# Graph attention: the leaky slope made from the masked scores, by a single-source VectorE step and an addition on POOL

**Profile.** How to read it: one execution, slowest core, us unless ns; L and a number is a source line. 1 busy time by engine, 2 the same in 40 slices (tenths; PEclk the granted TensorE clock), 3 DMA queues, 4 the chain that set the end, 5 groups by cost and what they waited for, 6 DMA issues and landing times. The chain is left out here.

```text
span 250.3 us, 5106 instructions; the slowest of 8 cores (242.0 to 250.3 us)
## 1 busy us (share of the span) xinstructions
PE 206.4 (82%) x1787; PEld 134.8 (54%) x1787; DVE 190.0 (76%) x588; ACT 153.4 (61%) x303; POOL 35.8 (14%) x45
## 2 busy tenths in 40 slices
PE   1609894799599999999999889888999999877781
PEld 0305552456266756765597757533776676434441
DVE  2563891979539994899433995799999989899995
ACT  2402693579467985698354644255479981488970
POOL 4000020000016030140001041340002003210021
PEclk9955899599859999999999999999999999999998
DMA  6967667069940000000000000000000000000001
GB/s 130 164 160 187 137 66 104 23 160 191 230 188 4 0 3 0 0 3 5 0 0 3 3 0 0 0 4 0 0 3 0 5 0 3 21 10 1 13 0 42
DMA packets 7815, 11.65 MB, mean 47 GB/s; under 512 B 752, under 2 KB 6512, under 8 KB 7408
## 3 DMA queue, kind: packets, MB, share of 16 engines
q1 hardware_dynamic: 5680, 9.25, 15.1%
q0 software_dynamic: 2112, 2.10, 6.7%
HBM read 11.35 MB, written 2.10 MB: 54 GB/s over the span
## 5 line engine op out<-in xcount | busy, mean ns | idle before, releaser
L676 PE MATMUL tr_ps<-ident,probs 128*128 128x128 f32 x416 | 65.8, 287 | 7.0 <-ACT probs L921 5.7
L926 ACT ACTIVATE probsT<-tr_ps 128x512 f32<-128x512 f32 x90 | 52.4, 599 | 23.8 <-PE tr_ps L676 23.4
L676 PEld LDWEIGHTS tr_ps<-ident,probs 128*128 128x128 f32 x416 | 48.2, 145 | 25.3 <-ACT probs L921 13.0
L917 ACT ACTIVATE probs<-masked,negmax 128x512 f32<-128x512 f32 x64 | 43.4, 718 | 7.9 <-DVE negmax L1096 7.8
L921 ACT ACTIVATE probs<-masked,negmax 128x512 f32<-128x512 f32 x40 | 29.1, 734 | 6.8 <-DVE negmax L1096 6.7
L1096 DVE CUSTOM_DVE_ANT_0 masked<-scores_ps,bias 128x512 f32<-128x512 f32 x43 | 28.8, 686 | 2.2 <-PE scores_ps L716 2.0
L1079 DVE SCALAR_TENSOR_TENSOR leaky<-stack,s_c 128x512 f32<-128x512 f32 x32 | 24.6, 781 | 0.2
L689 PE MATMUL acc_ps<-probsT,V 128*32 128x128 f32 x512 | 23.8, 291 | 0.8 <-ACT probsT L926 0.6
L780 PE MATMUL work_ps<-stack,y_parts 128*128 128x512 bf16 x96 | 23.2, 379 | 1.2 <-ACT y_parts L946 1.0
L1096 DVE CUSTOM_DVE_ANT_0 masked<-leaky,adj_s 128x512 f32<-128x512 f32 x32 | 21.7, 689 | 1.2
L594 POOL TENSOR_TENSOR rstd<-vare,half_neg 128x4 f32<-128x4 f32 x8 | 10.3, 1288 | 81.0 <-DVE vare L1128 81.0
(11 more groups left out here) (166 smaller groups left out, 319.6 us busy)
## 6 DMA issues: line engine op xcount, KB each, us to landing
parts_d<-scratch SPq DMA_DIRECT2D x4, 384.0 KB, 3.9
rest_s<-rest_w_in SPq DMA_DIRECT2D x1, 1474.0 KB, 14.7
stack<-parts_d SPq DMA_DIRECT2D x10, 128.0 KB, 6.1
adj_s<-adj_in POOLq DMA_DIRECT2D x2, 512.0 KB, 9.9
adjT_s<-adjT_in POOLq DMA_DIRECT2D x2, 512.0 KB, 12.2
stack<-parts_d SPq DMA_DIRECT2D x4, 256.0 KB, 9.2
stack<-parts_d SPq DMA_DIRECT2D x4, 192.0 KB, 4.8
stack<-parts_d SPq DMA_DIRECT2D x2, 384.0 KB, 6.7
```

The costliest lines, as they stand in the source:

```text
L676: ins = nc.tensor.transpose(tr[t % 2][:, c * P:(c + 1) * P], probs[:, t % DEEP, c * P:(c + 1) * P], ident[:])
L917: nc.scalar.activation(probs[:, t % DEEP, :], masked[:, t % DEEP, :], ACT.Exp, bias=negmax[:, t:t + 1], scale=-1.0).then_inc(exp_done, 1)
L926: nc.scalar.activation(probsT[:, t % TURNED_DEEP], chunks(tr[t % 2]), ACT.Copy).then_inc(evac_act, 1)
```

**Old kernel.**

- time, median of 3: 252.2 us (251.41 to 253.43)
- the profiled execution: its span, slowest core: 250.3 us (cores 242.0 to 250.3)
- PE busy: 206.4 us (82%)
- DVE busy: 190.0 us (76%)
- ACT busy: 153.4 us (61%)
- POOL busy: 35.8 us (14%)
- granted TensorE clock, median of each die: 0.956 and 0.955

**Computes.**

```python
l_src = jnp.einsum('bihc,hc->bih', h, a_src)
l_dst = jnp.einsum('bjhc,hc->bjh', h, a_dst)
logits = jax.nn.leaky_relu(l_src[:, :, None, :] + l_dst[:, None, :, :], ALPHA)   # ALPHA = 0.2
logits = jnp.where(adj_matrix[..., None] == 1, logits, NEG_INF)
probs = jax.nn.softmax(logits, axis=2)
out = jnp.einsum('bijh,bjhc->bihc', probs, h)
```

**Patch.** With y the masked value 0.2-scaled and negated, and s the source score scaled by 0.2, the slope becomes y + 4 min(y, s). The mask now comes first, straight from the bank of the target scores in layer 2 and from a copy in layer 3. Then a single-source step on DVE (`bend`) makes 4 min(y, s) in a ring of 3 tiles, and an addition on POOL (`add`) puts it onto the masked tile in place. Both take the row's minimum along in column 512, so that the exponential's bias passes through the slope too; rows are padded to 516 columns. ACT no longer writes the scaled rows: 8 copies of targets are left of 18. The planner's costs, priorities and limits are set anew, for every stage of both graphs, and so the order of all planned work can differ.

```diff
-LEAKY_DEEP = 3
...
-        targets = add("targets2_out", b, 0, add("targets", b, 0, y1T_out), ("rel", b, 3 * R - 1) if b else None)
+        targets = add("targets", b, 0, y1T_out)
...
-            leaky = add("leaky", b, tile, targets, scores, leaky)
-            mask = add("mask", b, tile, leaky, ("masks", b, 0))
-            evac = add("evac", b, tile, add("turn", b, tile, add("exp", b, tile, mask)))
+            mask = add("mask", b, tile, targets, ("masks", b, 0), mask)
+            evac = add("evac", b, tile, add("turn", b, tile, add("exp", b, tile, add("add", b, tile, add("bend", b, tile, mask, scores)))))
...
-            targets = add("targets_out", b, 1 + h, add("targets", b, 1 + h, y2T_out, targets, mask))
+            targets = add("targets_out", b, 1 + h, add("targets", b, 1 + h, y2T_out, targets, mask),
+                          ("rel", b, 3 * R - 1) if b else None)
...
-                leaky = add("leaky", b, tile, ("targets_out", b, 1 + h), scores, leaky)
-                mask = add("mask", b, tile, leaky)
-                four.append(add("evac", b, tile, add("turn", b, tile, add("exp", b, tile, mask))))
+                mask = add("mask", b, tile, ("targets_out", b, 1 + h), mask)
+                leaky = add("add", b, tile, add("bend", b, tile, mask, scores))
+                four.append(add("evac", b, tile, add("turn", b, tile, add("exp", b, tile, leaky))))
...
-    "sum": -22, "rel_masks": -14, "exp": -31, "mask": 9, "ctx_out": 21, "leaky": 7, "rel": -3, "s3_out": -41,
...
+    "add": 214.5, "add 0": 159.5, "add 1": 337, "bend": 38.5, "bend 0": 121.5, "bend 1": 69, "bias0": -404.5,
+    "bias0 0": 281.5, "bias0 1": 110.5, "block_norm": -380, "block_norm 0": -5, "block_norm 1": 376.5,
...
-HASTE = 24.3
-SLACK = 0.095
+HASTE = 68
+SLACK = 0.14
...
-        masked, probs = sb("masked", [P, DEEP, N]), sb("probs", [P, DEEP, N])
+        masked, probs, bends = sb("masked", [P, DEEP, N + 4]), sb("probs", [P, DEEP, N]), sb("bends", [P, BENT_DEEP, N + 4])
...
+            def add_step(_b, t):
+                slot = masked[:, t % DEEP, 0:N + 2]
+                pool.wait_ge(bent, t - TILES0 + 1)
+                nc.gpsimd.tensor_tensor(slot, slot, bends[:, t % BENT_DEEP, 0:N + 2], ALU.add).then_inc(sloped, 1)
...
-                act.wait_ge(masked_done, t + 1)
                 if t >= DEEP:
                     act.wait_ge(turned, t - DEEP + 1)
                 tile = TILES[t]
                 if tile[0] == 0:
-                    nc.scalar.activation(probs[:, t % DEEP, :], masked[:, t % DEEP, :], ACT.Exp, bias=negmax[:, t:t + 1],
+                    act.wait_ge(masked_done, t + 1)
+                    nc.scalar.activation(probs[:, t % DEEP, :], masked[:, t % DEEP, 0:N], ACT.Exp, bias=negmax[:, t:t + 1],
                                          scale=-1.0).then_inc(exp_done, 1)
                 else:
+                    act.wait_ge(sloped, t - TILES0 + 1)
                     col = den_column(tile)
-                    nc.scalar.activation(probs[:, t % DEEP, :], masked[:, t % DEEP, :], ACT.Exp, bias=negmax[:, t:t + 1],
-                                         scale=-1.0, accum_out=den[tile[1]][:, col:col + 1]).then_inc(exp_done, 1)
+                    nc.scalar.activation(probs[:, t % DEEP, :], masked[:, t % DEEP, 0:N], ACT.Exp,
+                                         bias=masked[:, t % DEEP, N:N + 1], scale=-1.0, accum_out=den[tile[1]][:, col:col + 1]).then_inc(exp_done, 1)
...
-            def targets2_out_step(b, n):
-                act.wait_ge(targets_done[b], 1)
-                act.wait_ge(masked_done, TILES0)
-                if b:
-                    act.wait_ge(*made(b, f"rel{R - 1}"))
-                nc.scalar.activation(targets[b][:, 0, 1, :], target_banks[b][:], ACT.Copy, scale=ALPHA)\
-                    .then_inc(targets_out[b], 1)
             def targets_out_step(b, n):
                 act.wait_ge(targets_done[b], n + 1)
-                act.wait_ge(masked_done, NUMBER[2, b, 0, C - 1] + 1)
-                nc.scalar.activation(targets[b][:, n - 1, 0, :], target_banks[b][:], ACT.Copy)
-                nc.scalar.activation(targets[b][:, n - 1, 1, :], target_banks[b][:], ACT.Copy, scale=ALPHA)\
-                    .then_inc(targets_out[b], 1)
+                if n == 1:
+                    act.wait_ge(masked_done, NUMBER[2, b, 0, C - 1] + 1)
+                    if b:
+                        act.wait_ge(*made(b, f"rel{R - 1}"))
+                nc.scalar.activation(targets[b][:, n - 1, :], target_banks[b][:], ACT.Copy).then_inc(targets_out[b], 1)
...
+            nc.vector.memset(masked[:, :, N:N + 4], 0.0).then_inc(masked_cleared, 1)
...
-            leaky_at = {}
-            def leaky_step(b, t):
+            def mask_step(b, t):
                 layer, _b, h, c = TILES[t]
-                n = h if layer == 2 else 1 + h
-                direct = target_banks[b][:] if layer == 2 else targets[b][:, h, 0, :]
-                lower = targets[b][:, 0 if layer == 2 else h, 1, :]
-                dve.wait_ge(targets_out[b], n + 1)
-                dve.wait_ge(masked_done, t - LEAKY_DEEP + 1)
-                link(nc.vector.scalar_tensor_tensor(leaky[:, t % LEAKY_DEEP, :], direct, s_c[b][:, c, n:n + 1], lower,
-                                                    ALU.add, ALU.max))
-                leaky_at[t] = chain[0]
-            def mask_step(b, t):
-                layer, _b, _h, c = TILES[t]
+                least = masked[:, t % DEEP, N:N + 1]
                 if layer == 0:
                     dve.wait_ge(scores_done, t + 1)
                     dve.wait_ge(dve_chain, bias0_at[b, c])
-                    src, bias = scores0[t % len(scores0)][:], bias0[b]
+                    src, bias, scale, least = scores0[t % len(scores0)][:], bias0[b], -1.0, negmax[:, t:t + 1]
+                elif layer == 2:
+                    dve.wait_ge(masks_ready[b], 1)
+                    dve.wait_ge(targets_done[b], 1)
+                    src, bias, scale = target_banks[b][:], bias2[b], -ALPHA
                 else:
-                    dve.wait_ge(masks_ready[b], 1 if layer == 2 else 2)
-                    dve.wait_ge(dve_chain, leaky_at[t])
-                    src, bias = leaky[:, t % LEAKY_DEEP, :], (bias2 if layer == 2 else bias3)[b]
+                    dve.wait_ge(masks_ready[b], 2)
+                    dve.wait_ge(targets_out[b], h + 1)
+                    src, bias, scale = targets[b][:, h, :], bias3[b], -ALPHA
                 if t >= DEEP:
                     dve.wait_ge(exp_done, t - DEEP + 1)
-                nc.vector.tensor_tensor_reduce(out=masked[:, t % DEEP, :], in0=src, in1=bias[:, c, :], scale=-1.0,
-                                               scalar=BIG, op0=ALU.add, op1=ALU.min, accum_out=negmax[:, t:t + 1])\
+                nc.vector.tensor_tensor_reduce(out=masked[:, t % DEEP, 0:N], in0=src, in1=bias[:, c, :], scale=scale,
+                                               scalar=BIG, op0=ALU.add, op1=ALU.min, accum_out=least)\
                     .then_inc(masked_done, 1)
+            def bend_step(b, t):
+                layer, _b, h, c = TILES[t]
+                n = h if layer == 2 else 1 + h
+                dve.wait_ge(*(gat_taken(b, "s2") if layer == 2 else gat_taken(b, "s3")))
+                dve.wait_ge(masked_cleared, 1)
+                dve.wait_ge(masked_done, t + 1)
+                if t >= TILES0 + BENT_DEEP:
+                    dve.wait_ge(sloped, t - TILES0 - BENT_DEEP + 1)
+                nc.vector.tensor_scalar(bends[:, t % BENT_DEEP, 0:N + 2], masked[:, t % DEEP, 0:N + 2],
+                                        s_c[b][:, c, n:n + 1], 1 / ALPHA - 1, ALU.min, ALU.mult).then_inc(bent, 1)
...
-                nc.vector.tensor_scalar(s_c[b][:, :, 0], ps[:, 0:C], 1 - ALPHA, None, ALU.mult).then_inc(gat_out[b], 1)
+                nc.vector.tensor_scalar(s_c[b][:, :, 0], ps[:, 0:C], ALPHA, None, ALU.mult).then_inc(gat_out[b], 1)
```

More of the change, by code:

```diff
@@ L54 @@
 TILES0 = BATCH * T0
-ALL_TILES = BATCH * (T0 + T2 + T3)
 DEEP = 4
+BENT_DEEP = 3
 TURNED_DEEP = 12
-LEAKY_DEEP = 3
 GAT = ["y1T", "s2", "wh", "y2T", "s3", "h3"]
@@ L68 @@
 COSTS = {
-    "score": {TENSOR: 0.22}, "turn": {TENSOR: 0.45}, "sum": {TENSOR: 0.3}, "ctx": {TENSOR: 0.45}, "ctxT": {TENSOR: 0.45},
+    "score": {TENSOR: 0.22}, "turn": {TENSOR: 0.46}, "sum": {TENSOR: 0.28}, "ctx": {TENSOR: 0.45}, "ctxT": {TENSOR: 0.45},
     "wo": {TENSOR: 0.9}, "x1T": {TENSOR: 0.45}, "up": {TENSOR: 0.9}, "down": {TENSOR: 0.88}, "rel": {TENSOR: 0.9},
-    "relout": {TENSOR: 0.88}, "y1T": {TENSOR: 0.45}, "s2": {TENSOR: 0.75}, "targets": {TENSOR: 0.9}, "wh": {TENSOR: 0.9},
-    "sum2": {TENSOR: 0.9}, "y2T": {TENSOR: 0.45}, "s3": {TENSOR: 0.75}, "h3": {TENSOR: 0.9}, "sum3": {TENSOR: 0.3},
+    "relout": {TENSOR: 0.88}, "y1T": {TENSOR: 0.45}, "s2": {TENSOR: 0.75}, "targets": {TENSOR: 1.0}, "wh": {TENSOR: 0.9},
+    "sum2": {TENSOR: 0.9}, "y2T": {TENSOR: 0.45}, "s3": {TENSOR: 0.75}, "h3": {TENSOR: 0.9}, "sum3": {TENSOR: 0.28},
```

(103 more changed lines are left out.)

**Predicted.** VectorE and ScalarE together were taken to set the pace in the two attention layers with a leaky slope. 252.2 - 4.6 - 3 + 3 gave 247.6, and a little for newly ordered work 247 us, range 242 to 253.

**After the run.** Slower: a run takes 6.5% more time than it did.

The changed kernel takes 269.44 us (median of 4, 267.82 to 270.12) against 252.02 us for the kernel before on the same chip (median of 4, 251.41 to 253.43): a ratio of 1.0653, 95% interval 1.0601 to 1.0704. It is 17.4 us slower, and the forecast of 247 us lies on the other side. The profiled execution spans 266.9 us on its slowest core, 261.3 to 266.9 on all; the granted clock is 0.918 and 0.916 in the dies' medians.

A forecast was written before the change was run, and what follows sets the result against it.

The forecast's parts named there:

- DVE and ACT set the pace together in the two layers: Attention layers with a leaky slope, 40 tiles: VectorE 9.36 and 9.86 us busy of 10, ScalarE 10 and 9.35.
- the two windows that the prediction was read from: 190 to 200 us and 230 to 240 us of the profile before, with VectorE and ScalarE nearly full, POOL nearly idle.
- The two stretches of 16 tiles: Some 21 us each; work per tile of the VectorE and ScalarE pair goes from about 2.9 to 2.6 us.
- The single-source step on DVE at an estimated 0.43 us: Replaces the leaky step; estimated from a bf16 step of 0.294 us for 512 columns, f32 taking half again as long.
- 0.32 us less DVE time per tile: Shorter step on each of 40 tiles, 12.9 us of VectorE work in all; the two 16-tile stretches shrink by 4.6 us.
- The addition at 1.28 us: 40 POOL additions, each just under the pace of 1.3 to 1.4 us per tile, so they fit.
- The rival: Single-source step keeps 0.75 us or is slowed by busy POOL, additions lengthen the chain: about 256 us; slower by over 1%: 0.16.
- other slack and for ACT's copies: Slack outside the two stretches and ten ScalarE copies of 0.6 us dropped: perhaps 3 us gained.
- 3 us given back: Four fills, each longer by 0.96 us, some 3 us where nothing covers them, and small POOL norm steps queuing behind additions.
- the newly ordered work: A little gained from the new order of work, taking the forecast from 247.6 to 247 us.

**Why the prediction was wrong.**

**The main cause.** The DVE steps and the POOL additions of the new slope exclude one another, and so alternate where the prediction had them overlap. With POOL's addition cut to 2 columns, all waits and the order kept, the kernel took 249.0 us instead of 269.4: those 20.5 us are more than the whole loss of 17.4. That the additions' length alone is not the cause is shown by two other runs. With the single-source step made slower by itself (0.747 for 0.49 us), but in a form that never waited for an addition, the kernel took 262.3 us, and its steady pace fell from 2.02 to 1.56 us per tile. And 40 additions that nobody waits for, put beside the kernel before, cost 29 us (282.4 for 253.1). The Trainium skill states the rule in "SBUF — State Buffer", section "Who interferes with whom": VectorE's second pair of ports is also POOL's only one, a single-source step in its two-port form or a step with two SBUF inputs competes for it with a POOL instruction that reads SBUF, and the one that comes first holds it for its whole instruction while the other is blocked. The traces agree: 1.21 us for the single-source step beside an addition, ending 0.28 us after it; 1.76 us for a masking step beside one, against 0.68 alone.

**That DVE and ACT set the pace together in the two layers.** This held in the two windows that the prediction was read from, with both over 93% busy, and not throughout: in 170 to 180 us of the kernel before, DVE was busy 9.74 us of 10 and ACT 4.49. The two stretches of 16 tiles in the fourth layer, put at some 21 us each, were longer too: from the first leaky step to the end of the last one 28.2 and 24.6 us, with a steady pace of 1.50 and 1.27 us per tile. Two small slips change little: the durations named (0.78 + 0.69 + 0.73 + 0.60) make 2.8 us per tile and not about 2.9, and 40 times 0.32 is 12.8 and not 12.9.

**The single-source step on DVE at an estimated 0.43 us, in place of a leaky step of 0.75.** Nearly right for the step alone: 0.47 to 0.49 us, with the next step starting 0.40 us after it. It was 0.846 us on average in the kernel, because it waited for additions.

**0.32 us less DVE time per tile, and from it 4.6 us less in those two stretches.** This failed even without contention. With the addition of 2 columns the steady pace was 1.30 us per tile, before 1.27, and the part from the third layer's source scores to the end took 111.6 to 113.5 us over the 8 cores, before 112.4. The sum compared durations and left out the dependence: the step now follows the mask and reads its minimum, and waits 0.20 us for it whenever nothing else is planned between.

**The addition at 1.28 us, "so it fits but becomes a third nearly full engine".** This is the step that failed and turned the sign: the prediction let each addition run beside the DVE steps at no cost to either. 1.28 us is what an addition takes when no DVE step stretches it (min 1.272 in the kernel); beside a masking step with two SBUF inputs it took 1.65, in the median too. And a POOL busy for 1.28 of every 1.3 us leaves no time for DVE steps that can't run beside it. Pace as measured: 1.65 + 0.37 until the next step is through = 2.02 us per tile, 0.75 above before.

**The rival.** The prediction named it, a single-source step "slowed by a POOL that is busy beside it", and gave it 256 us and a low chance. The mechanism was the right one and its size was not: the extra time is on most tiles (25 of the 40 single-source steps were stretched), and on the additions and on other DVE steps as well (a single-source bf16 step of 2048 columns that the change did not touch went from 0.69 to 1.22 us, 9.7 us for 5.3 over its 8 steps).

**The gains from order and slack.** The prediction counted 3 us for other slack and for ACT's copies, 3 us given back, and well under 1 us for the newly ordered work. The new priorities are worth 6 us: with the old ones the kernel took 275.6 us. They could not make up for the rest. With the addition cut to 2 columns the kernel took 249.0 us, close to the 247 that were forecast, but that is in part luck: the 4.1 us by which this is below the kernel before lie, as far as the cores' times tell, ahead of the layers with a slope, where the prediction had put next to nothing.

The trace of before already held the sign. One leaky step of 32 took 1.79 us and not 0.75, and it ran beside a POOL addition of 512 columns. The two rows are from the timelines of DVE and of POOL of the kernel before:

```profile
167.72 1.79 DVE L1079 SCALAR_TENSOR_TENSOR leaky<-stack,s_c 128x512 f32<-128x512 f32 x1
...
167.68 1.28 POOL L583 TENSOR_TENSOR t_s<-y,rest_s 128x512 f32<-128x512 f32 x1 [1.30 <-DVE y L1165]
```

The addition starts at 167.68 and ends at 168.96; the leaky step starts 0.04 us after it and ends at 169.51, 0.55 us after the addition; with 40 additions put beside the kernel before, a masking step ended 0.55 us after its addition too. The mean of 0.781 against a median of 0.748 us for these 32 leaky steps was the same event. Read as an exclusion, it says that one addition takes about 1 us (1.79 less 0.75) of DVE's time, and 40 of them make a forecast on the slow side.

**What stays open.** With the single-source step in the slower form the kernel is still 9.2 us above before, and takes 126.4 to 127.4 us from the third layer's source scores to the end, for 112.4. Its pace of 1.56 us per tile is what DVE needs (0.67 + 0.61 + 0.28), with POOL as full beside it, and its additions and bf16 steps still show the exclusion (medians of 1.52 us, mean of 1.17); how the 9.2 us divide was not run. An addition that keeps POOL as busy without reading SBUF was not tried, nor the new order with the old computation.

**What to carry to other kernels.**

Work given to POOL is not free for DVE: where the DVE steps beside it are single-source in the fast form or have two SBUF inputs, do not take the larger of the two engines' times per tile; expect something nearer to their sum. Here the larger was 1.3 us, the sum of the durations 2.45 (0.68 + 0.49 + 1.28), and the measured pace 2.02. Before such a change, look in the trace for a DVE step that happened to run beside a POOL step, and compare the maximum of its group with its median. And when a step is replaced by a shorter one that needs the result of the step just ahead of it, count from start to start with the dependence, not the durations.

**What the runs showed of the hardware.**

- With a DVE instruction made slower the kernel was 7 us faster: 0.49 us per step on 514 columns of f32 in one row, up to 1.22 beside an addition, and 0.747 on 513 columns written as 3 rows, never longer.
- The exclusion holds for the fused masking step and for the three-operand step with a scalar as well, not only for plain two-tensor operations (of these one, `y_parts`, took 1.75 us in the changed kernel beside the addition at 169.18, where it took 0.68 before): their longest took 1.78 and 1.80 us beside f32 additions of 514 columns. With one of the two inputs in PSUM the three-operand step stayed at 0.75.
- A blocked instruction looks busy. Its time in the rows contains the wait: DVE was busy 205.1 us beside the full additions and 183.2 beside those of 2 columns, with the same 595 instructions. In the changed kernel the idle time ahead of the single-source steps names only the masking step (5.6 us), and never POOL.
- The size of the POOL operation doesn't protect it: one of 2 columns took 0.19 us alone and 0.57 beside a masking step.
